# Maximum term of two score chunks as four 32-row matmuls, ahead of the other score terms

## The edit

The maximum term leaves `score` and becomes a function of its own, `subtract_max`, which is called for both chunks of a pair ahead of the `score` of the first of them (in the last step only for the first pair of chunks; chunks 2 and 3 have it directly before their own `score`). It contracts 32 rows in place of 64: the maxima are laid out in four quarters of the partition dimension, one for each of the two halves of the two chunks of a pair, so the four matmuls of two chunks read four different quarters of rows. The wait for the free PSUM buffer goes with it. The columns that `score_for_max` writes, the output pattern of the row maximum and the selector follow the new layout.

```diff
@@ score_for_max @@
                 for c in range(C):
+                    place = c % 2 * 2 + c // 2
                     for j in range(2):
                         rows = slice(j * HALF, (j + 1) * HALF)
-                        last = pe.matmul(ps_score[:, t % 2, j * 512 + c * P:j * 512 + (c + 1) * P],
+                        last = pe.matmul(ps_score[:, t % 2, j * 512 + place * P:j * 512 + (place + 1) * P],
                                          qT_hi[rows, slot, c, t * P:(t + 1) * P],
@@ score @@
-            def score(s, b, slot, c):
+            def subtract_max(s, c):
                 if c >= 2:
                     pe.wait_ge(p_hi_ready, C * s + c - 1)
                 else:
                     pe.wait_ge(max_ready, T * s + c + 3)
+                pe.wait_ge(maxT_ready, s + 1)
+                for j in range(2):
+                    rows = slice(j * HALF + c % 2 * DK, j * HALF + c % 2 * DK + DK)
+                    pe.matmul(ps_score[:, c % 2, j * GT:(j + 1) * GT],
+                              selector[rows, c // 2, :, :].rearrange("p e k -> p (e k)"), nmaxT[rows, :],
+                              start=True, stop=False)
+
+            def score(s, b, slot, c):
                 pe.wait_ge(qT_ready, C * s + c + 1)
-                pe.wait_ge(maxT_ready, s + 1)
                 halves = [slice(j * HALF, (j + 1) * HALF) for j in range(2)]
                 keys = [kd[:, c, b, :, :].rearrange("p e k -> p (e k)") for kd in (kd_hi, kd_lo)]
                 terms = ((keys[0], qT_hi[:, slot, c, :]), (keys[0], qT_lo[:, slot, c, :]),
-                         (keys[1], qT_hi[:, slot, c, :]),
-                         (selector[:, c, :, :].rearrange("p e k -> p (e k)"), nmaxT[:, :]))
+                         (keys[1], qT_hi[:, slot, c, :]))
                 for n, (lhsT, rhs) in enumerate(terms):
                     for j, rows in enumerate(halves):
                         last = pe.matmul(ps_score[:, c % 2, j * GT:(j + 1) * GT], lhsT[rows, :], rhs[rows, :],
-                                         start=n == 0, stop=n == len(terms) - 1)
+                                         start=False, stop=n == len(terms) - 1)
                 last.then_inc(scored, 1)
@@ step of the loop (the first step has the same order) @@
                 for n in range(2):
+                    subtract_max(s, 2 * n)
+                    subtract_max(s, 2 * n + 1)
                     score(s, b, slot, 2 * n)
                     score(s, b, slot, 2 * n + 1)
                     project_q(s + 1, s, 1 - slot, n + 1)
@@ last step @@
+            subtract_max(G1, 0)
+            subtract_max(G1, 1)
             score(G1, B1, 1, 0)
             score(G1, B1, 1, 1)
             project_out(G0, G1, 1, range(2, C))
+            subtract_max(G1, 2)
             score(G1, B1, 1, 2)
             project_out(G0, G1, 2, range(0, 2))
+            subtract_max(G1, 3)
             score(G1, B1, 1, 3)
@@ row_max (VectorE) @@
-                V.tensor_reduce(nmax[:, t, :].rearrange("p (j h) -> p j h", j=2)[:, :, 0:HEADS // 2],
-                                ps_score[:, t % 2, :].rearrange("p (j h k) -> p j h k", j=2, k=KEYS),
+                V.tensor_reduce(nmax[:, t, :].rearrange("p (r h) -> p r h", r=HPC)[:, :, 0:HEADS // HPC],
+                                ps_score[:, t % 2, :].rearrange("p (r h k) -> p r h k", r=HPC, k=KEYS),
                                 AX_X, ALU.max, negate=True).then_inc(max_ready, 1)
@@ selector (GpSimd, once) @@
-            for j in range(2):
+            for j in range(HPC):
                 pool.wait_ge(masks_ready, 2 + j)
                 gp.affine_select(out=selector[:, :, :, :], in_=selector[:, :, :, :], compare_op=ALU.not_equal,
-                                 fill=SSCALE, base=-j * HALF, pattern=[[-2, C], [-1, 2], [0, KEYS]],
+                                 fill=SSCALE, base=-j * DK, pattern=[[-2, C // 2], [-1, 2], [0, KEYS]],
                                  channel_multiplier=1).then_inc(masks_ready, 1)
```

More of the change, by code:

```diff
@@ L133, in build @@
         kd_lo = sb("kd_lo", [P, C, B, 2, KEYS], F16)
-        selector = sb("selector", [P, C, 2, KEYS], F16)
+        selector = sb("selector", [P, C // 2, 2, KEYS], F16)
         own_half = sb("own_half", [P, 2], F32)
@@ L595, in _ @@
             pe.wait_ge(kd_lo_ready, 2)
-            pe.wait_ge(masks_ready, 4)
+            pe.wait_ge(masks_ready, 6)
+            subtract_max(0, 0)
+            subtract_max(0, 1)
             score(0, 0, 0, 0)
@@ L599, in _ @@
             project_q(1, 0, 1, 1)
+            subtract_max(0, 2)
+            subtract_max(0, 3)
             score(0, 0, 0, 2)
```

## The program it belongs to

```python
x = x + tanh(g_xattn) * xattn(layernorm(x), ctx, ctx)      # 16 heads of 32, 64 keys
x = x + tanh(g_ffn)   * ffn(layernorm(x))                  # x rounded to 8 bits, ternary weight
# inside xattn
scores = einsum('bhqd,bhkd->bhqk', qh, kh) * scale
attn = softmax(scores, axis=-1)
out = einsum('bhqk,bhkd->bhqd', attn, vh)
return concat(out) @ Wo + bo
```

## The kernel as it stood

| | |
|---|---|
| time, median of 3 runs | 617.88 us (617.86 to 618.13) |
| profiled execution, own time | 617.47 us |
| its span in the trace | 615.5 us |
| TensorE (PE) busy | 560.7 us, 91% |
| VectorE (DVE) busy | 485.5 us, 79% |
| GpSimd (POOL) busy | 422.1 us, 69% |
| ScalarE (ACT) busy | 402.4 us, 65% |
| mean granted TensorE clock | 0.994 of full speed |
| chain of work that ended last | PE 54%, DVE 24%, ACT 9% |

### One profiled run, no edit

The page is one execution under the profiler, slowest core; times in us unless marked ns, Lnnn a source line. Parts: engine busy times, 40 slices in busy tenths (PEclk is TensorE's granted clock), DMA queues, the critical chain, the costliest instruction groups (busy, mean ns, idle before and its releaser), DMA issues.

```text
span 615.5 us, 12086 instructions
## 1 busy us (share of the span) xinstructions
PE 560.7 (91%) x4547; PEld 275.0 (45%) x4576; DVE 485.5 (79%) x945; ACT 402.4 (65%) x618; POOL 422.1 (69%) x349
## 2 busy tenths in 40 slices
PE   2879799999999999999989999999979999997994
PEld 1334445454454545454444545444444544444441
DVE  5998778879697878879696878879796885849485
ACT  3858694866858484876858485776938487281751
POOL 4676559587686858587685848678584858365774
PEclk9999999999999999999999999999999999998998
DMA  8962772857759392957759392876759284624215
GB/s 311 282 163 74 119 207 52 252 100 211 148 123 225 64 281 55 248 107 207 147 124 226 61 277 50 262 107 175 168 86 267 52 210 66 177 53 121 71 34 171
DMA packets 176009, 94.38 MB, mean 153 GB/s; under 512 B 166608, under 2 KB 167120, under 8 KB 170064
## 3 DMA queue, kind: packets, MB, share of 16 engines
q1 hardware_dynamic: 175952, 93.61, 62.0%
HBM read 38.80 MB, written 16.78 MB: 90 GB/s over the span
## 4 chain that ended last, share of the span: by engine, by line
PE 54%; DVE 24%; ACT 9%; issue 7%; DMA 4%; POOL 1%; SPq 1%; DVEq 0%; ACTq 0%; POOLq 0%
PE ps_proj L366 34%; PE ps_score L427 9%; PE ps_proj L502 5%; DVE nmax L892 3%; DVE ps_tr L948 3%; DVE pT_lo L876 3%; DVE res L929 3%; ACT att_hilo L655 2%; ACT p L690 2%; DMA attT<-att_hilo 2%; ACT pT_hi L692 2%; DVE qT_lo L887 2%; DVE res L899 2%; DVE att_hilo L958 2%; PE ps_score L399 2%
## 5 line engine op out<-in xcount | busy, mean ns | idle before, releaser
L366 PE MATMUL ps_proj<-wo_hi,attT 128*128 128x512 f16 x512 | 164.0, 382 | 4.8 <-DMA attT<-att_hilo 3.2
L366 PE MATMUL ps_proj<-xnT,wq_hi 128*128 128x512 f16 x512 | 152.6, 380 | 2.5 <-DMA xnT<-xn_hilo 2.0
L1198 POOL TENSOR_TENSOR pT_lo<-p,pT_hi 128x1024 f16<-128x1024 f32 x48 | 101.8, 2136 | 55.1 <-ACT pT_hi L692 55.1
L1187 POOL TENSOR_TENSOR xn_hilo<-xn,xn_hilo 128x512 f16<-128x512 f32 x64 | 75.5, 1190 | 40.1 <-ACT xn_hilo L655 40.1
L366 PE MATMUL ps_proj<-wo_lo,attT 128*128 128x512 f16 x256 | 97.5, 381 | 0.0
L366 PE MATMUL ps_proj<-xnT,wq_lo 128*128 128x512 f16 x256 | 97.0, 379 | 0.0
L1209 POOL TENSOR_TENSOR res<-res,bias_b 128x512 f32<-128x512 f32 x64 | 79.4, 1271 | 21.8 <-DVE pT_lo L876 21.4
L1205 POOL TENSOR_TENSOR res<-res,bo_b 128x512 f32<-128x512 f32 x64 | 80.3, 1290 | 0.0
L366 PEld LDWEIGHTS ps_proj<-wo_hi,attT 128*128 128x128 f16 x512 | 50.1, 98 | 64.5 <-issue 7.4
L892 DVE TENSOR_REDUCE nmax<-ps_score 128x16 bf16<-128x1024 f32 x64 | 76.2, 1216 | 0.0
L366 PEld LDWEIGHTS ps_proj<-xnT,wq_hi 128*128 128x128 f16 x512 | 46.8, 98 | 65.3 <-issue 9.3
(11 more groups left out here) (120 smaller groups left out, 1112.1 us busy)
## 6 DMA issues: line engine op xcount, KB each, us to landing
res<-in_x SPq DMA_DIRECT2D x16, 1024.0 KB, 6.2
x_in<-in_x SPq DMA_DIRECT2D x15, 1024.0 KB, 7.5
out_x<-res SPq DMA_DIRECT2D x15, 1024.0 KB, 5.2
x_in<-in_x SPq DMA_DIRECT2D x2, 512.0 KB, 4.6
y<-in_L_xattn_Wq SPq DMA_DIRECT2D x1, 1024.0 KB, 7.9
pT_hi<-in_L_ffn_ternary_weight SPq DMA_DIRECT2D x1, 1024.0 KB, 5.9
att<-in_L_xattn_Wo SPq DMA_DIRECT2D x1, 1024.0 KB, 7.8
attT<-att_hilo SPq DMA_TRANSPOSE x45, 3.0
```

Of the source, the lines that this page charges most:

```text
L366: last = pe.matmul(dst, lhsT, rhs, start=k0 and n == 0, stop=k1 and n == len(pairs) - 1)
L1187: gp.tensor_tensor(xn_hilo[:, t, 1, :], xn[:, t % 2, :], xn_hilo[:, t, 0, :], ALU.subtract).then_inc(xn_split, 1)
L1198: gp.tensor_tensor(pT_lo[:, 2 * c:2 * c + 2, :].rearrange("p a n -> p (a n)"), p32[:, c % 2, :], pT_hi[:, 2 * c:2 * c + 2, :].rearrange("p ...
```

## On the chip

New time over old: 1.0091, so slower.

The change made the kernel slower: 623.62 us (median of 4, 622.02 to 625.17) against 617.87 us (median of 4, 616.14 to 618.13), ratio 1.0091 with a 95% interval of 1.0073 to 1.0109. The profiled execution took 623.75 us, its span is 621.8 us (before: 617.47 and 615.5 us).

A forecast was written before the change was run, and what follows sets the result against it. TensorE, busy 91% of the span, was taken to bound the kernel where the change acts. A loss of 0.2 us in each of 14 steps gave 617.9 + 2.8 = 620.7 us, range 617.0 to 624.0.

The forecast's parts named there:

- one slot would be saved when four quarters run together: Score groups on TensorE: one of eight slots goes from each group of two chunks, 2 x 0.22 = 0.43 us per step.
- gave the slot up in the second group: Second score group: TensorE arrives at about 298.48, waits until about 299.05 to 299.1; the first group's gained slot is lost.
- the loss would not be absorbed later: After the second group: the next projection and what follows shift with it, so about 0.2 us per step stays lost.
- the size of the loss per step: Loop step: the next projection starts at 300.75 instead of 300.53, a loss of about 0.2 us, in 14 steps.
- the sum 299.1 + 7 x 0.22 + 0.15: Second score group: ScalarE's release, seven slots, then leaving the group and switching heights; next projection put at 300.75.
- the first and last groups come out near zero: Groups outside the loop's 14 steps, cut or ordered otherwise: claimed to add about nothing to the total.
- The strongest way to the other side: Later stages absorb the second group's shift, first group's slot kept: 2.1 us less, 615.8 us; faster by over 0.2% given 0.17.
- The switch between heights: Score groups on TensorE: going from quarters to halves estimated at up to 0.1 us, from the switch to full-height matmuls.

## Looking back

### Why the prediction was right in direction and short in size

- **The main cause of the slowdown** is a wait that moved. To put chunk 3's maximum term beside chunk 2's, it must come ahead of chunk 2's terms, and it writes the PSUM buffer that ScalarE is still reading for chunk 1. In these traces TensorE starts its matmuls in program order, so chunk 2, whose buffer is free, waits too. In each step of the loop this costs 0.37 us (start at 302.23 instead of 301.86 us). The quarters themselves come out at nothing: they gain 0.10 us in the first group, and in the second the switch costs 0.11 us with no slot shared; 0.37 + 0.11 - 0.10 is the 0.38 us that a step lost. With the order of the change alone and 64-row matmuls throughout, the kernel took 622.85 us and 35.08 us per step, nearly all of the change's 623.62 us and 35.09 us; with three projection matmuls moved into the place of the wait, and the quarters kept, the slot was shared in the second group too and it took 616.22 us and 34.50 us per step, below the 617.64 us and 34.71 us of the kernel before. The Trainium skill says the same of the order in "TensorE: Matmul & The Clock Gate", Part 3, The mechanism: matmuls start and end strictly in program order. This trace agrees, with chunk 2's first pair at 302.55 us behind the held maximum term.
- **That one slot would be saved when four quarters run together** (0.22 us) was right: in the first group they start together and take one slot. But the projection behind that group gained 0.10 us and not 0.22 us, as the switch to 64 rows took 0.11 us; the prediction had TensorE arrive at the second group the full 0.22 us earlier, which changed nothing in its sum, as TensorE then waits anyway. It gave the slot up in the second group, and there the quarters of chunk 3 do start 0.59 us behind those of chunk 2.
- **That the loss would not be absorbed later** was right: the rest of the step is 28.35 us before and after, and TensorE's wait for VectorE in the last matmuls of the step stays at 0.7 us.
- **The step that failed is the size of the loss per step**: predicted 0.2 us, measured 35.09 - 34.71 = 0.38 us. Two terms were too small. First, the prediction let ScalarE's release stand where it was before the change, at most 4.93 us behind the start of the first group (299.1 - 294.17 us). But the switch from 32 to 64 rows in the first group delays chunk 0's scores by 0.11 us and with them everything that ScalarE does: its read starts 1.19 us behind the group's start instead of 1.08 us, and TensorE was released at 302.23 - 297.21 = 5.02 us. Second, from the release to the next projection it took 303.95 - 302.23 = 1.72 us where the prediction had 1.65 us (it gave 0.1 us to leave the group and half of the 0.1 us that it allowed for the switch). Together 0.16 us, times 14 steps 2.2 us. As it is written, the sum 299.1 + 7 x 0.22 + 0.15 gives 300.79 and not 300.75; the latter comes with 0.215 us for a slot.
- **That the first and last groups come out near zero** was wrong. The first step has the loop's order and lost 42.31 - 41.81 = 0.50 us; its second group took 2.37 instead of 1.83 us. From the first group of the last step to the end of the traces it was 45.53 instead of 45.38 us, 0.15 us more. There chunks 2 and 3 each gained a switch (1.08 instead of 0.97 us) and the first group shared a slot (1.73 instead of 1.83 us), which makes 0.11 us. The end of the trace itself varies as much: with the order alone, without a 32-row matmul, the same stretch took 45.60 us.
- **The rest of the difference between the two traces** is small in sum. The spans differ by 6.3 us. 14 steps x 0.38 us make 5.3 us, the first and last step 0.65 us. In the remaining 0.35 us, slower and faster pieces nearly cancel: 0.3 us more ahead of the first score group, 0.15 us more in one step of the loop whose wait was longer (2.46 us for its second group), 1.2 us more in the turn to the last step, where the clock was low for longer, and 1.3 us less in two steps of the loop that each have a longer rest in both traces (29.32 and 30.32 us before, 28.57 and 29.76 us after). The longer wait belongs to the change; that the other pieces do not is argued from their places, and one trace of each kernel does not show it.
- **The strongest way to the other side**, that later stages take up the second group's shift, did not happen; it would have given 615.8 us. Times near it came when the wait was gone and quarters stood only where two chunks share them: with three projection matmuls in the place of the wait (616.22 us), or with quarters in the first group only (616.34 us).
- **The switch between heights** was put in the prediction as an estimate of up to 0.1 us, from the starts around the switch from 64 to 128 rows. It is 0.11 us (0.33 us between starts in place of 0.22 us), and it takes half of what a shared slot gives. The Trainium skill states in "TensorEngine Tiling (Array Packing)", Key Properties, that a change of tiling mode drains TensorE. The trace fits this, with two starts 0.11 us further apart at each change of height; that the engine drains in that time is not seen directly. With the maximum term of each chunk of the second group on its own in 32 rows, three switches and no shared slot, the kernel took 620.68 us, slower than before though the second group had no wait.

### What to carry to other kernels

When matmuls of two buffers are put side by side on TensorE, the wait of the later buffer comes along: look up when that buffer is released against when the engine arrives, and if the engine is early, put independent work between, which turned a loss of 0.38 us per step into a gain of 0.21 us here. Count one more switch for each change of the contracted height, on TensorE and again on whoever waits for the first result of the group: a slot of 0.22 us saved by sharing left 0.10 us. Where the buffers are free in time in only some of the places, change only those: with the first group alone the kernel took 616.34 us against 617.64 us.

### What the runs showed of the hardware

A switch between 32 and 64 contracted rows costs as much in either direction: starts 0.32 us apart at 335.29 us and 0.31 us apart at 336.04 us (against 0.22 us) in the kernel where chunk 3's term went back to its place.

In the turn to the last step TensorE idles for 1.92 us behind VectorE, and the matmuls after it run in part at half the clock (1.2 instead of 2.4 GHz). Before, the granted clock is 0.50 from 562.50 to 565.40 us and 1.00 from there to 570.10 us; after, it is 0.50 from 568.40 to 575.20 us. One row each of the busy times of a stretch, from the first group of step 14 to that of step 15, for the kernel before and then the kernel after (stretch, length, busy us of PE, PEld, DVE, ACT, POOL, granted clock, DMA share, GB/s):

```profile
540.07:570.16 30.09, 26.06 (x238) 12.90 (x240) 20.54 (x33) 14.81 (x20) 18.31 (x14) 0.94 0.32 79
```

```profile
544.59:576.29 31.70, 27.62 (x237) 13.41 (x240) 20.63 (x33) 14.93 (x20) 18.31 (x14) 0.89 0.32 80
```

And output projection matmuls of that step in the two timelines, again before and then after:

```profile
566.52 0.39 PE L366 MATMUL ps_proj<-wo_hi,attT 128*128 128x512 f16 x1
566.74 0.38 PE L366 MATMUL ps_proj<-wo_lo,attT 128*128 128x512 f16 x1
```

```profile
571.63 0.61 PE L366 MATMUL ps_proj<-wo_hi,attT 128*128 128x512 f16 x1
572.03 0.63 PE L366 MATMUL ps_proj<-wo_lo,attT 128*128 128x512 f16 x1
```

They start 0.22 us apart in one and 0.40 us in the other. The longer stretch at half the clock costs about 1.2 us. With the order alone the stretch between the second group of step 14 and the last step took 23.75 us, as before the change (23.72 us), while with chunk 3's term put back it took 25.12 us, as in the change (24.96 us). Whole step 14 took 30.08 us before, 31.70 us in the change, but 30.10 us with the projection matmuls in the place of the wait, which has all the 32-row matmuls of the change. This speaks for the single execution rather than the kernel, but with one trace of each kernel it is not shown. A difference of 1 us between two single traces is therefore weak evidence; the steps of the loop, most of which repeat to 0.02 us, are better.
